# Router work placed inside the last attention group, inverse root by GpSimd's power and a Newton step, logits by 16-row products

**Profile.** How to read it: one execution, slowest core, us unless ns; L and a number is a source line. 1 busy time by engine, 2 the same in 40 slices (tenths; PEclk the granted TensorE clock), 3 DMA queues, 4 the chain that set the end, 5 groups by cost and what they waited for, 6 DMA issues and landing times. The chain is left out here.

```text
span 1674.5 us, 23871 instructions
## 1 busy us (share of the span) xinstructions
PE 1441.1 (86%) x7122; PEld 1150.0 (69%) x7131; DVE 1018.5 (61%) x2127; ACT 785.9 (47%) x1491; POOL 565.8 (34%) x584
## 2 busy tenths in 40 slices
PE   1457787887999999999977999999999976299995
PEld 1346555666888888888866888888888853278884
DVE  6886766554666666666666666666666666863331
ACT  2545454454554545454544545455454535353432
POOL 1133434323323332333321342342333210165553
PEclk8579897999999999999988999999999998599998
DMA  5201000010000000001002001000000019046564
GB/s 176 101 26 38 26 13 0 1 60 32 20 13 31 19 31 13 19 31 41 31 1 82 20 13 31 19 31 13 31 19 13 1 54 387 31 79 116 101 109 67
DMA packets 56303, 81.10 MB, mean 48 GB/s; under 512 B 3440, under 2 KB 32624, under 8 KB 56256
## 3 DMA queue, kind: packets, MB, share of 16 engines
q1 hardware_dynamic: 47520, 60.07, 10.5%
q0 software_dynamic: 8736, 20.45, 7.0%
HBM read 61.90 MB, written 18.61 MB: 48 GB/s over the span
## 5 line engine op out<-in xcount | busy, mean ns | idle before, releaser
L667 POOL TENSOR_SCALAR probs<-probs,row_sum_inv 128x512 f32<-128x512 f32 x256 | 175.8, 693 | 462.6 <-DVE row_sum_inv L1399 462.6
L970 ACT ACTIVATE probsT_hi<-ps 128x512 fp32r<-128x512 f32 x256 | 150.6, 589 | 238.5 <-PE ps L1882 238.5
L943 ACT ACTIVATE probs<-masked_scores,neg_max 128x512 f32<-128x512 f32 x256 | 184.7, 722 | 31.3 <-DVE neg_max L1380 30.2
L1411 DVE TENSOR_TENSOR probsT_lo<-ps,probsT_hi 128x512 fp32r<-128x512 f32 x256 | 176.5, 690 | 29.5 <-ACT probsT_hi L970 25.6
L1380 DVE CUSTOM_DVE_ANT_0 masked_scores<-ps,penalty 128x512 f32<-128x512 f32 x256 | 174.9, 684 | 32.0 <-DVE x_tok L1441 14.8
L1882 PE MATMUL ps<-ident,probs 128*128 128x128 f32 x1024 | 154.5, 274 | 1.8 <-DVE probsT_lo L1411 1.0
L1882 PEld LDWEIGHTS ps<-ident,probs 128*128 128x128 f32 x1024 | 128.4, 142 | 35.9 <-DVE probsT_lo L1411 1.4
L1441 DVE SCALAR_TENSOR_TENSOR x_tok<-ps,y_gate,x_tok 128x512 f32<-128x512 f32 x128 | 96.1, 751 | 63.9 <-PE ps L1723 62.0
L1427 DVE TENSOR_TENSOR oT_lo<-ps,oT_hi 128x512 fp32r<-128x512 f32 x64 | 44.3, 692 | 139.9 <-ACT oT_hi L982 139.9
L1721 PE MATMUL ps<-kT_hi,qT_hi 128*128 128x512 f32 x256 | 109.9, 429 | 6.9 <-DVE neg_max L1380 3.9
L1721 PE MATMUL ps<-xT_hi,wq_hi 128*128 128x512 f32 x256 | 111.4, 435 | 0.4 <-PE ps L1744 0.4
(11 more groups left out here) (322 smaller groups left out, 3416.2 us busy)
## 6 DMA issues: line engine op xcount, KB each, us to landing
wq_raw<-in_L_xattn_Wq SPq DMA_DIRECT2D x16, 512.0 KB, 3.3
wo_raw<-in_L_xattn_Wo SPq DMA_DIRECT2D x16, 512.0 KB, 3.4
x_tok<-in_x SPq DMA_DIRECT2D x4, 1024.0 KB, 7.5
gate_up<-in_fside_BxS2xS SPq DMA_DIRECT2D x4, 1024.0 KB, 5.5
out_y<-x_tok SPq DMA_DIRECT2D x4, 1024.0 KB, 8.8
expert_raw<-in_L_ffn_gate_w SPq DMA_DIRECT2D x8, 512.0 KB, 8.4
expert_raw<-in_L_ffn_up_w SPq DMA_DIRECT2D x8, 512.0 KB, 8.7
expert_raw<-in_L_ffn_down_w SPq DMA_DIRECT2D x8, 512.0 KB, 8.8
```

The costliest lines, as they stand in the source:

```text
L667: ins = G.tensor_scalar(pr[h][:, i, :], pr[h][:, i, :], rinv[h][:, i:i + 1], 1.0, ALU.mult, ALU.mult)
L943: A.activation(pr[h][:, i, :], sm[i][:, :], ACT.Exp, bias=nbias[h][:, i:i + 1], scale=-1.0, accum_out=rsum[h][:, i:i + 1]).then_inc(s_exp[ ...
L970: A.activation(pTh[:, i, :], ps[:, 2 + i % 2, :], ACT.Copy).then_inc(s_pth, 1)
L1411: V.tensor_tensor(pTl[:, i, :], ps[:, 2 + i % 2, :], F32R_AS_F32(pTh[:, i, :]), ALU.subtract).then_inc(s_ptl[i % 2], 1)
```

**Starting point.**

| | us |
|---|---|
| median of 3 runs | 1671.76 (1670.48 to 1674.28) |
| the profiled execution's time | 1676.24 |
| its span in the profile | 1674.5 |
| PE busy | 1441.1 (86%) |
| DVE busy | 1018.5 (61%) |
| ACT busy | 785.9 (47%) |
| POOL busy | 565.8 (34%) |
| mean granted clock of TensorE | 0.937 |

**Computes.**

```
x = x + tanh(g_xattn[0]) * smooth_quant_experts(layernorm(x), ...)
x = x + tanh(g_ffn[0])   * ternary_ffn(layernorm(x), ...)
x = x + tanh(g_xattn[1]) * attention(layernorm(x), ctx, mask, Wq, Wk, Wv, Wo)   # 16 heads of 128
x = x + tanh(g_ffn[1])   * moe(layernorm(x))

# moe: 8 experts, the 2 best for each token
var = mean(xf * xf, axis=-1)
router_in = norm_w * (xf * rsqrt(var + 1e-6))
logits = router_in @ router_w.T            # [2048, 8]
probs = softmax(logits); topw, topi = top_k(probs, 2); topw /= sum(topw)
y = sum over the 2 experts of topw * 4 * down(silu(gate(x)) * up(x))
```

**Modification.** The statistics of batches 0, 1 and 2 and the normalized rows of batches 0 and 1 are now made on VectorE in the last group of the attention, and the transposes of the router's weights and of batch 0's rows on TensorE before the last projection. The square root of ScalarE and VectorE's reciprocal are replaced by GpSimd's power of -0.5 and one Newton step on VectorE. The router's weights lie as high and low side by side, so that one product of 16 rows with the high part of x and one of 8 rows with the low part replace three products of 8; the two halves of the logits are added after the transposes. The transposes of the next batch stand behind the product of the one before, chunk by chunk. The split of an expert's low weights is six instructions of 512 columns instead of one of 3072, and expert 0's stands behind the low parts of batch 3. ScalarE splits two experts instead of three before the plan, and one more after it. The buffers of the normalized rows are four instead of one.

```diff
-        def group(n0, m0, last, following=None):    # GpSimd
+        def inverse_root(k, into, x_, n):
+            wait_alone(pool, s_var, LN_D + k, s_passed)
+            G.tensor_tensor(into, x_, exponent[:, :].broadcast_to([P, n]), ALU.pow).then_inc(s_std, 1)
...
+            if last is None:
+                inverse_root(1, early_rstd[:, 0:TT], early_x[:, 0:TT], TT)
             normalize(n0 + 2, 0)
...
+            else:
+                inverse_root(2, early_rstd[:, TT:2 * TT], early_x[:, 0:TT], TT)
+                inverse_root(3, early_rstd[:, 2 * TT:], early_x[:, :], 2 * TT)
...
+        inverse_root(4, rms_inv[:, :], rms_x[:, :], B * TT)
```

```diff
-        with act.Fori(0, B - 1) as b:                                  # ScalarE
-            ln_std(LN_D + b + 1)
-            router_batch(b)
-        expert_hi(0)
-        router_batch(B - 1)
-        act.wait_ge(s_ssq, LEAD + B * TT)
-        A.activation(rms[:, :], ssq[:, :], ACT.Sqrt, bias=eps_q[:, :], scale=1.0 / D).then_inc(s_rms, 1)
+        router_hi(0)
+        router_squares(0)
+        router_squares(1)
+        for b in range(B):
+            if b:
+                router_hi(b)
+            logits_out(b)
+            if b < 2:
+                router_squares(2 + b)
+            if b == 2:
+                expert_hi(0)
```

```diff
+        def root_inverse(into, x_, t_, k):                             # VectorE
+            dve.wait_ge(s_std, LN_D + k)
+            rc.link(V.tensor_tensor(t_, into, into, ALU.mult))
+            rc.link(V.tensor_tensor(t_, t_, x_, ALU.mult))
+            rc.link(V.tensor_scalar(t_, t_, -0.5, 1.5, ALU.mult, ALU.add))
+            rc.link(V.tensor_tensor(into, into, t_, ALU.mult))
...
                 if more_s:
                     inverse_sum(n + 1, TT - 1, 1 - h)
+                if router and u in (0, 2):
+                    early_sums(u // 2, early_tiles(u // 2, range(TT)))
+                    early_factors(u // 2, TT)
+                if router and u in (1, 3):
+                    early_apply(u // 2)
...
+                if router and u == 3:
+                    router_weights()
+                    early_sums(2, early_tiles(2, range(TT)))
...
+                        if router and u == 3 and j:
+                            dve.wait_ge(s_yadd[(j - 1) % 2], LEAD + m * 2 + (j - 1) // 2 + 1)
+                            V.bn_stats(stats[:, j - 1, :], xt[:, 3 * TT + j - 1, :])
...
+        early_sums(3, V.bn_stats(stats[:, TT - 1, :], xt[:, B * TT - 1, :]))
+        early_factors(2, 2 * TT)
...
-            V.tensor_tensor(w_lo[:, s, :], w_raw[s][:, :], F32R_AS_F32(w_hi[:, s, :]),
-                            ALU.subtract).then_inc(s_wlo, 1)
+            for c in range(0, WROW, WROW // PIECES):
+                part = slice(c, c + WROW // PIECES)
+                ins = V.tensor_tensor(w_lo[:, s, part], w_raw[s][:, part], F32R_AS_F32(w_hi[:, s, part]), ALU.subtract)
+            ins.then_inc(s_wlo, 1)
...
+        router_lo(0)
+        early_apply(2)
+        early_apply(3)
+        for b in range(1, B):
             router_lo(b)
-            norm_apply(ch, (b + 1) * TT, LN_D + b + 1, s_dxn, dxn)
         expert_lo(0)
-        router_lo(B - 1)
+        dve.wait_ge(s_ssq, LEAD + B * TT)
+        V.tensor_scalar(rms_x[:, :], ssq[:, :], 1.0 / D, Q_EPS, ALU.mult, ALU.add).then_inc(s_var, 1)
+        root_inverse(rms_inv[:, :], rms_x[:, :], rms_t[:, :], 4)
...
+        ch.link(V.tensor_copy(lg[:, :, :], parts[:, :, NE:2 * NE]))
+        ch.link(V.tensor_tensor(lg[:, :, :], parts[:, :, 0:NE], lg[:, :, :], ALU.add))
```

```diff
+        def router_turn(b):                                            # TensorE
+            pe.wait_ge(s_dxn, b + 1)
+            for t in range(DT):
+                pe.wait_ge(s_dxl, LEAD + max(0, (b - 1) * DT + t + 1))
+                for j in range(TT):
+                    mm = T.transpose(ps[:, t, j * P:(j + 1) * P], dxn[b][:, j, t * P:(t + 1) * P], ident[:, :])
+                mm.then_inc(s_dxt, 1)
+        def router_product(b):
...
+                T.matmul(ps[0:2 * NE, 4, :], rwc[:, t, :], dxh[:, t, :], start=(t == 0), stop=False)
+                mm = T.matmul(ps[0:NE, 4, :], rwc[:, t, 0:NE], dxl[:, t, :], start=False, stop=(t == DT - 1))
...
+                    if router and u == 3:
...
+                        router_turn(0)
                     project_out(grp, n, m0 + bl)
...
         for b in range(B):
-            pe.wait_ge(s_dxn, b + 1)
...
-                mm = three(ps[0:NE, 4, :], rwh[:, t, :], rwl[:, t, :], dxh[:, t, :], dxl[:, t, :], t == 0, t == DT - 1)
...
+            router_product(b)
+            if b + 1 < B:
+                router_turn(b + 1)
+            router_logits(b)
```

More of the change, by code:

```diff
@@ L40 @@
 NY = 4
+PIECES = 6
 LEAD = 1
@@ L91, in flamingo_gated_kernel @@
     rstd = buf(persistent, "rstd", [P, TT], FP32)
+    early_mv = buf(persistent, "early_mean_var", [P, B * TT, 2], FP32)
+    early_x = buf(persistent, "early_variance", [P, 2 * TT], FP32)
+    early_rstd = buf(persistent, "early_rstd", [P, B * TT], FP32)
+    exponent = buf(persistent, "exponent", [P, 1], FP32)
     h_scale = buf(persistent, "h_scale", [P, 1], FP32)
@@ L212, in flamingo_gated_kernel @@
     pr_ = ExitStack()
-    rwh = buf(pr_, "router_hi", [P, DT, NE], FP32R)
-    rwl = buf(pr_, "router_lo", [P, DT, NE], FP32R)
+    dxn_first = buf(pr_, "d_x_normed0", [P, TT, D], FP32)
+    rwc = buf(pr_, "router_hi_lo", [P, DT, 2 * NE], FP32R)
     ssq = buf(pr_, "sum_sq", [P, B * TT], FP32)
-    rms = buf(pr_, "rms", [P, B * TT], FP32)
+    rms_x = buf(pr_, "mean_square", [P, B * TT], FP32)
+    rms_t = buf(pr_, "rms_correction", [P, B * TT], FP32)
     rms_inv = buf(pr_, "rms_inv", [P, B * TT], FP32)
-    lgT = buf(pr_, "logitsT", [NE, S], FP32)
+    lgT = buf(pr_, "logitsT", [2 * NE, S], FP32)
     lg = buf(pr_, "logits", [P, B * TT, NE], FP32)
@@ L261, in flamingo_gated_kernel @@
     cpart = [buf(pr_, f"combine_part{i}", [P, NPC], BF16) for i in range(3)]
-    dxn = buf(pr_, "d_x_normed", [P, B * TT, D], FP32)
     pr_.close()
+    pn = ExitStack()
+    room = buf(pn, "room_before_normed", [P, 3 * TT, D], FP32)
+    dxn_third = buf(pn, "d_x_normed2", [P, TT, D], FP32)
+    dxn_last = buf(pn, "d_x_normed3", [P, TT, D], FP32)
+    dxn_second = buf(pn, "d_x_normed1", [P, TT, D], FP32)
+    pn_junk = ExitStack()
+    room_junk = buf(pn_junk, "room_before_squares", [P, 8], FP32)
+    junk = buf(pn_junk, "squares", [P, D], FP32)
+    pn_junk.close()
+    dxn = [dxn_first, dxn_second, dxn_third, dxn_last]
+    pn.close()
     xs.close()
@@ L285, in flamingo_gated_kernel @@
     nw_raw = buf(px, "norm_raw", [NE, D], FP32)
-    rw = buf(px, "router_scaled", [NE, D], FP32)
     px.close()
@@ L412, in flamingo_gated_kernel @@
     s_ssq = sem("d_sum_sq")
-    s_rms = sem("d_rms")
     s_dxt = sem("d_transposed")
@@ L547, in _, with store_normed @@
                 load_group(bp * NG + g, g)
+        def store_normed(b):
+            sp.wait_ge(s_dxn, b + 1)
+            sp.dma_start(normed_rows[b * S:(b + 1) * S, :].rearrange("(n p) d -> p n d", p=P),
+                         dxn[b][:, :, :]).then_inc(s_xst, 16)
+        store_normed(0)
+        store_normed(1)
         sp.wait_ge(s_yadd[1], LEAD + 2 * 2 * NG * 2)
@@ L558, in _ @@
                 store_x(2 + b)
-            sp.wait_ge(s_dxn, b + 1)
-            sp.dma_start(normed_rows[b * S:(b + 1) * S, :].rearrange("(n p) d -> p n d", p=P),
-                         dxn[:, b * TT:(b + 1) * TT, :]).then_inc(s_xst, 16)
+            if b == 1:
+                store_normed(2)
+                store_normed(3)
     @block.gpsimd
@@ L570, in _ @@
         G.memset(ones[:, :], 1.0)
+        G.memset(exponent[:, :], -0.5)
         pool.wait_ge(c_pool, 1)
@@ L958, in evict_q, with group @@
             A.activation(qh[h][:, :], ps[:, bank, :], ACT.Copy).then_inc(s_qh, 1)
-        def group(n0, m0, last, following=None):
+        def group(n0, m0, last, following=None, router=False):
             for u in range(4):
@@ L999, in _, with router_hi, logits_out, router_squares @@
                 group(n0 + g * 4, m0 + g * 2, False)
-            group(n0 + 4 * (NG - 1), m0 + 2 * (NG - 1), True, following=2 if bp == 0 else None)
-        def router_batch(b):
+            group(n0 + 4 * (NG - 1), m0 + 2 * (NG - 1), True, following=2 if bp == 0 else None, router=bp == 1)
+        def router_hi(b):
             for t in range(DT):
                 act.wait_ge(s_dxt, LEAD + b * DT + t + 1)
+                if b and t == 0:
+                    act.wait_ge(s_lgT, b)
                 A.activation(dxh[:, t, :], ps[:, t, :], ACT.Copy).then_inc(s_dxh, 1)
+        def logits_out(b):
+            act.wait_ge(s_lgT, b + 1)
+            A.activation(lgT[:, :], ps[0:2 * NE, 4, :], ACT.Copy).then_inc(s_lgTE, 1)
+        def router_squares(b):
+            act.wait_ge(s_dxn, b + 1)
             for i in range(TT):
                 act.wait_ge(s_ssq, LEAD + b * TT + i)
[L1007 to L1010, removed]
```

(118 more changed lines are left out.)

**After the run.** New time over old: 0.9956, so close to no change.

The changed kernel took 1666.78 us in the median of 8 runs (1659.55 to 1669.53), the kernel before 1671.38 us in 8 runs. The ratio is 0.9956, with a 95% interval from 0.9944 to 0.9968: 5 to 9 us less. The two medians alone are 4.6 us apart, a quotient of 0.9972, which lies outside that interval; I cannot say why. Timed side by side once more, the two kernels took 1666.58 and 1674.56 us, 8.0 us apart, ratio 0.9955 (0.9937 to 0.9972). So the gain is 5 to 8 us, and no single figure within that is firm. The profiled execution of the changed kernel took 1667.32 us (span 1665.6), that of before 1676.24 us. The two spans differ by 8.9 us, 1.5 us more than the ratio says (7.4 us), so I read places in the profiles and not their whole lengths.

What follows compares the result with a forecast made beforehand. One chain behind the last attention product, with little overlap of the two heavy engines, sets the time: 1671.8 - 13.5 (router) + 4.5 (last group) = 1662.8 us; predicted 1662.5 us, range 1654 to 1670.

Steps and rivals of the forecast that it cites:

- VectorE's idle third: Attention groups: VectorE works 13.49 of 20.00 us; its idle time was to take most of the last group's added work.
- some 16 us of new work: Last attention group, VectorE: three batches' statistics (8 us), two normalizations, two GpSimd waits; 4.5 us come out at its end.
- the router's chain falls from 50.5 to 37 us: Last addition to x to first scaling of the logits: about 37 us instead of 50.5, 13.5 us less.
- The rounds of the three further batches: Router behind batch 0: 7.5 us each, two rounds carrying ScalarE's squares and the third the expert's high part.
- The head: Start of the router's chain behind the last addition: statistics of one tile, power and Newton step, about 3.5 us.
- The low part and product of the first batch: Router, batch 0: low part 2.4 us and the tail of its product 1 us.
- The tail: End of the router's chain: low weights in six pieces 4 us, then power, Newton step and extra copy 3 us.
- the 8 long products in place of 12: Router's logits: 8 long matmuls instead of 12, counted within the chain's 13.5 us saving.
- the plan and the experts stay within 1 us: Plan and expert stages behind the router: should stay within 1 us.
- the six pieces of the low weights: End of the router's chain, ahead of the root: 4 us instead of 3.4 us.
- The feared way to a slower kernel: Last group: blocks stall every score and projection, power takes several us each; group grows 14 us; 1676 us, slower 0.10.
- its second half: Router's root, in the strongest way to a slower kernel: grows by 4 us more, part of the 1676 us.

**Why the prediction was right on the whole, and where its steps missed.**

Forecast were 1662.5 us, 9 us less, in a range of 1654 to 1670; measured are 1666.8 us, 4.6 us less by the medians and 7.4 us by the ratio. The direction and the range held. The main cause of the gain is the placement: with statistics, normalized rows and first transposes of the router moved out of the last attention group again, and nothing else undone, the kernel took 1681.1 us, 1.0042 of the one before, so that the whole gain was gone. In the order of that run the work costs 19.7 us on VectorE's line behind the group, and it costs 7.5 us within it. What it would cost behind the group in the old order was not run.

- The forecast had VectorE's idle third in the group take most of some 16 us of new work, with 4.5 us coming out at the group's end. The direction was right, but this was the term that was sized worst: the group grew by 7.5 us, so that about half was taken. The statistics of the second batch with their power and Newton step are one block of about 5 us ahead of the low part of the last head's probabilities, and there TensorE has no other head's work queued. It waited 4.0 us instead of 1.0, and its next five products ran at 0.43 instead of 0.23 us, the lower of its two clock levels (the granted clock was 0.68 in that stretch, 1.00 before): 3.0 and 1.8 of the 7.5 us. With the same block one unit earlier and the same instructions the group was 2.1 us shorter; the kernel's time, 1666.8 us at ratio 0.9945, does not show it beyond its interval, as the router took 1.4 us more there at a lower clock. The mean idle share of an engine does not tell this; the queue of its partner does.
- That the router's chain falls from 50.5 to 37 us was right in its mechanism and 2 us too short: it fell by 11.5 us, to 39.7 from start to start (39.0 from the end of the last addition). The terms of the forecast add up to 36.4 us, which it called about 37. The rounds of the three further batches, sized at 7.5 us each, took 7.2, 7.6 and 6.2 us up to the last low part. The head was sized at 3.5 us and took 5.2 us: GpSimd's power on 8 values a row took 1.64 us, and a VectorE instruction that takes 0.17 us elsewhere took 0.91 us beside GpSimd's constants. The low part and product of the first batch took 4.4 instead of 3.4 us, its products at 0.43 us. The tail (low weights, last root, sum of the two halves of the logits) was sized at 7 us and took 8.3 us, 2.9 us of it GpSimd's power on 16 values a row.
- The forecast gave the 8 long products in place of 12 no term of their own, as part of the router's shorter chain. That held: with three products of 8 rows put back, the router was 2.7 us longer and the ratio 0.9977.
- That the plan and the experts stay within 1 us missed. The plan did, with 34.6 us in every trace. The experts' tiles 2 to 14 took 2.9 us less, and the forecast had counted the six pieces of the low weights only as a cost of 0.6 us on the chain. They cost 0.25 us there and bring 2.7 us later: with the low weights in one piece again the experts' tiles took 60.8 us instead of 58.1.
- The feared way to a slower kernel (blocks that stall all scores of the group by 14 us, and a power of several us each time) did not come: the block of unit 0 cost TensorE 1.2 us and its power took 1.05 us. But its second half, a root longer by 4 us, is in the tail: the power of the last root stood bare, and with ScalarE's square root and VectorE's reciprocal back in its place alone the kernel took 1663.7 us, ratio 0.9930 against 0.9956, with a router shorter by 3.9 us. The power started at 1413.97 us because VectorE's mean square stood behind the low weights; its sums of squares were ready at 1399.7 us. Whether an earlier mean square would hide the power as well was not run.

Two errors of 3 and 2 us against the forecast and one of 3 us for it stand behind a total that looks close. The mechanism of the placement was right; that the total is close is in part luck, since the third had no part in the forecast's reasoning.

Where the experts' time came from is seen on GpSimd, which issues the gathers and scatters. The kernel with the low weights in one piece, timeline of GpSimd and the VectorE instructions beside it (start, us, engine, line):

```profile
1468.46 4.53 POOL L783 DMA_INDIRECT out_y<-expert_rows,row_token  x1 [1.22 <-ACT expert_rows L1098]
1473.29 3.99 POOL L765 DMA_INDIRECT gathered<-normed_rows,row_token  x1 [0.30 <-issue]
```

```profile
1468.14 3.35 DVE L1568 TENSOR_TENSOR expert_lo<-expert_raw,expert_hi 128x3072 fp32r<-128x3072 f32 x1
...
1472.98 3.35 DVE L1568 TENSOR_TENSOR expert_lo<-expert_raw,expert_hi 128x3072 fp32r<-128x3072 f32 x1
```

and GpSimd in the changed kernel at the same two instructions:

```profile
1470.26 1.86 POOL L783 DMA_INDIRECT out_y<-expert_rows,row_token  x1 [1.22 <-ACT expert_rows L1098]
1472.90 1.08 POOL L765 DMA_INDIRECT gathered<-normed_rows,row_token  x1 [0.78 <-issue]
```

The two VectorE instructions end at 1471.49 and 1476.33. The issues that start beside them end 1.50 and 0.95 us later, after 4.53 and 3.99 us; two more in the same stretch end 0.92 and 0.93 us behind their VectorE instruction. That is nearly the time that a scatter's and a gather's issue take when nothing long runs beside them (1.59 and 1.06 us), as if each began its work only then. Issues that were already running when such an instruction began kept their 1.01 to 1.60 us. With pieces of 0.69 us the same two take 1.86 and 1.08 us. The kernel before had 4.53 and 3.98 us there. The gather comes late, and TensorE waits: in the one-piece kernel a tile's transposes start 0.60 us late on a gather at 1480.13, and the chain between 1470 and 1500 runs through the gathers and scatters, while in the changed kernel it runs through TensorE's products. TensorE's waits between 1448 and 1510 that only the one-piece kernel has add up to 2.4 of the 2.7 us:

```profile
PE ps L2161 <- issue: 1.6, 2, 0.8
PE ps L2124 <- DMA gathered<-normed_rows,row_token: 0.8, 2, 0.6
```

The Trainium skill, SBUF — State Buffer, section "Who interferes with whom", says that a VectorE instruction with two SBUF inputs contends with a GpSimd instruction that reads SBUF, and that the port pair they share is an exclusive lock. By that rule an issue waits for the VectorE instruction to end, and the trace agrees: both inputs of the low weights lie in SBUF, the issues read their row numbers there, and they last 4.53 and 3.99 us instead of 1.86 and 1.08. The same section of the Trainium skill tells of a probe in which a two-input VectorE instruction (`tensor_tensor`) was not seen to stall GpSimd's transfers; here the issues beside such an instruction were longer, and for this case the measurement decides. That it is this port, and not another cause of the long issues, was not isolated.

**What to carry to other kernels.**

Work moved into a stretch where an engine is a third idle is not free: look for the unit in which its partner still has work queued, and put the block there (one unit earlier it was 2.1 us here; parts shorter than the gap were not run). Look at what a short instruction at the end of a chain waits for: the last root cost 3.9 us because it could start only behind 3.6 us of VectorE's low weights, though its inputs had been ready for 14 us. An instruction of another engine that runs under a long one ahead of it cost nothing here. That GpSimd's root saves time inside a stream of ScalarE's exponentials was the reason for it, but no run puts a price on that. Cut a VectorE instruction of several us into pieces where GpSimd issues indirect transfers beside it, and look for the gain at the transfers (2.7 us here) and not at the instruction, which became 0.25 us longer.

**What the runs showed of the hardware.**

- GpSimd's power took 1.05 us for 128x4 values, 1.64 us for 128x8 and 2.91 us for 128x16, some 0.15 us for each further column, where ScalarE's square root of 128x16 took 0.31 us and VectorE's reciprocal 0.24 us.
- A table load of ScalarE took 1.28 us, and going from the exponential to the square root and back took two. The Trainium skill, ScalarE: Activation LUTs, section "Table sets: the hidden batching unit", puts the two functions in different sets; the trace of the last root by ScalarE agrees, with two loads.
- Six subtractions of 512 columns took 3.61 us on the chain (0.69 us each, overlapping), one of 3072 columns 3.35 us: cutting cost a quarter of a us.
- GpSimd's indirect issues lasted up to 4.53 us when they started beside a VectorE instruction of 3.35 us, and 1.0 to 2.1 us where the pieces were 0.69 us long.
- A stall of 4.0 us in the last unit of the attention cost TensorE more than its length: the next five products took 0.43 us each instead of 0.23.
- A VectorE instruction with one tensor input on 128x8 values took 0.91 us while GpSimd wrote its constants, and 0.17 us elsewhere; those with two tensor inputs just ahead of and behind it kept their 0.17 us. The traces do not say why.
